# Two dilated-convolution and expert blocks on one core: routing in one pass over 36 tiles, six weight folds and the bias splits moved later, accumulator cleared by tile

**Trace summary.** How to read it: one execution, slowest core, us unless ns; L and a number is a source line. 1 busy time by engine, 2 the same in 40 slices (tenths; PEclk the granted TensorE clock), 3 DMA queues, 4 the chain that set the end, 5 groups by cost and what they waited for, 6 DMA issues and landing times.

```text
span 635.2 us, 16711 instructions
## 1 busy us (share of the span) xinstructions
PE 469.9 (74%) x6007; PEld 412.2 (65%) x6007; DVE 449.4 (71%) x1206; ACT 390.2 (61%) x723; POOL 190.3 (30%) x226
## 2 busy tenths in 40 slices
PE   4699992005999999998955595701299999999964
PEld 3466672004999999998634375600289999999963
DVE  3899559696677777767578279659947777666653
ACT  1326686730777777876558835666057777777743
POOL 9200002004333775433210000200253367733430
PEclk9899997555999999999976697955579999999997
DMA  9933203221111111040220000012111111100008
GB/s 177 265 138 80 70 9 125 79 79 31 29 25 25 46 49 37 24 159 19 82 90 2 0 1 1 1 54 64 53 40 28 25 36 46 45 25 26 23 30 295
DMA packets 37666, 38.62 MB, mean 61 GB/s; under 512 B 5350, under 2 KB 28084, under 8 KB 37588
## 3 DMA queue, kind: packets, MB, share of 16 engines
q1 hardware_dynamic: 31796, 27.69, 15.3%
q0 software_dynamic: 5056, 9.76, 5.6%
q10 hardware_dynamic: 736, 0.11, 0.2%
HBM read 23.09 MB, written 12.09 MB: 55 GB/s over the span
## 4 chain that ended last, share of the span: by engine, by line
PE 63%; DVE 17%; ACT 11%; issue 3%; DMA 3%; POOL 1%; SPq 0%; DVEq 0%; POOLq 0%; ACTq 0%
PE bank L1508 8%; PE bank L1509 7%; PE bank L1510 7%; PE bank L1531 7%; PE bank L1528 7%; PE bank L1527 7%; PE bank L1388 4%; PE bank L1584 3%; PE bank L1462 3%; ACT slab_b L724 2%; ACT orelu L643 2%; PE bank L1429 2%; PE bank L1523 2%; DVE rows L1035 2%; DVE slab_b L1105 2%
## 5 line engine op out<-in xcount | busy, mean ns | idle before, releaser
L698 ACT ACTIVATE slab_c<-bank 128x512 f32<-128x512 f32 x198 | 118.3, 597 | 122.4 <-PE bank L1510 118.7
L1508 PE MATMUL bank<-slab_b,w1hi 128*128 x792 | 146.8, 222 | 8.9 <-issue 3.9
L1178 DVE SCALAR_TENSOR_TENSOR slab_c<-slab_c 128x512 f16<-128x512 f32 x198 | 135.8, 686 | 16.7 <-ACT slab_c L705 10.0
L1509 PE MATMUL bank<-slab_b,w1hi 128*128 x792 | 146.9, 223 | 0.0
L1510 PE MATMUL bank<-slab_b,w1lo 128*128 x792 | 146.9, 223 | 0.0
L499 POOL DMA_INDIRECT land<-routed,inv x72 | 77.7, 1079 | 153.1 <-DVE inv L1122 87.9
L705 ACT ACTIVATE slab_c<-slab_c 128x512 f16<-128x512 f32 x198 | 122.8, 621 | 0.0
L505 POOL DMA_INDIRECT expert_out<-slab_a,inv x72 | 84.4, 1172 | 96.7 <-DVE slab_a L1188 94.9
L1188 DVE SCALAR_TENSOR_TENSOR slab_a<-bank,gates,slab_a 128x128 f32 x198 | 69.1, 349 | 60.8 <-PE bank L1531 59.9
L1527 PE MATMUL bank<-w2hi,slab_c 128*128 x792 | 109.7, 219 | 0.0
L1528 PE MATMUL bank<-w2lo,slab_c 128*128 x792 | 109.7, 219 | 0.0
(11 more groups left out here) (267 smaller groups left out, 855.0 us busy)
## 6 DMA issues: line engine op xcount, KB each, us to landing
routed<-rows SPq DMA_DIRECT2D x8, 612.0 KB, 3.6
slab_c<-expert_out SPq DMA_DIRECT2D x8, 576.0 KB, 5.9
slab_b<-in_x_dram SPq DMA_DIRECT2D x8, 288.0 KB, 6.9
slab_a<-in_x_dram SPq DMA_DIRECT2D x4, 576.0 KB, 8.1
slab_d<-slab_c SPq DMA_DIRECT2D x32, 72.0 KB, 2.0
slab_d<-in_L_ffn_w_dram SPq DMA_DIRECT2D x1, 2048.0 KB
out_dram<-slab_a SPq DMA_DIRECT2D x3, 576.0 KB, 2.9
land<-routed,inv POOLq DMA_INDIRECT x72, 2.8
```

Source lines behind the costliest of these rows:

```text
L698: nc.scalar.activation(ring_h[:, u % 3, :], bank_h[u % 4][:], ACT.Gelu, scale=1.0 / (XS * WS_))\
L1178: STT(out=ring_hlo[:, u % 3, :], in0=ring_h[:, u % 3, :], scalar=HS, in1=ring_hhi[:, u % 3, :], op0=ALU.mult, op1=ALU.subtract).then_inc(h ...
L1508: mm(hv, hi[c], xhi, start=True, stop=False)
L1509: mm(hv, hi[c], xlo, start=False, stop=False)
```

**Starting point.**

- median of 3 runs: 639.23 us (638.95 to 640.55)
- profiled execution, time: 636.95 us
- profiled execution, span: 635.2 us
- PE busy: 469.9 us (74% of the span)
- DVE busy: 449.4 us (71%)
- ACT busy: 390.2 us (61%)
- POOL busy: 190.3 us (30%)
- mean granted clock: 0.866

**Task.**

```python
x = x + _L0_conv_ref(_ln_c(x), ...)       # 4 dilated depthwise branches, mixed, then 1x1 convolution, relu
t = _to_tokens(x)
t = t + _L0_ffn_ref(_ln_t(t), ...)        # 8 experts, 2 per token
x = _from_tokens(t, x)
x = x + _L1_conv_ref(_ln_c(x), ...)       # batch norm, sign, 3x3 grouped convolution, batch norm, prelu
t = _to_tokens(x)
t = t + _L1_ffn_ref(_ln_t(t), ...)

def _ffn_ref(x, gate_w, gate_b, w1, b1, w2, b2):
    gate_logits = flat_x @ gate_w + gate_b
    raw_weights = jax.nn.softmax(gate_logits, axis=-1)
    top_w, top_idx = jax.lax.top_k(raw_weights, 2)
    gate_output = (one_hot * top_w[..., None]).sum(axis=-2)
    h = jax.nn.gelu(jnp.einsum('td,edh->teh', flat_x, w1) + b1, approximate=False)
    expert_out = jnp.einsum('teh,ehd->ted', h, w2) + b2
    combined = jnp.einsum('ted,te->td', expert_out, gate_output)
```

**Patch.** It has four parts.

1. `pick_pairs`, `pair_gates`, ACT's `root` and `exps` run once for all 36 tiles. Their scratch (`logit`, `expd`, `tmp`, `best`) moves into `slab_b`, where the one-hot rows are written later, so `finish_rows` of the last two batches stands ahead of these.
2. The pairs (2, 3), (4, 5) and (6, 7) of the folds of layer 0 leave the tap stage and stand in `route(0)`, on banks 4 and 5. The pair (0, 1) moves ahead of `variance(2)`. Its low halves come after `w2_low_0`.
3. `split_b1` runs per layer: that of layer 0 is the first computing instruction of ACT, that of layer 1 comes after the first folds; on DVE the low half of layer 1 and all of b2 move behind `add_batch(3)`. The staging of the biases moves from `orelu` to `rows` and `land`.
4. POOL clears `acc` one tile behind each gather, and each `add_y` waits for its tile.

```diff
-        bank_prep = banks[6]
+        bank_prep = banks[2]
...
-        bank_w1 = ([banks[k] for k in (7, 6)], [banks[k] for k in (6, 7, 2, 3)])
+        bank_w1 = ([banks[k] for k in (7, 6, 4, 5, 4, 5, 4, 5)], [banks[k] for k in (6, 7, 2, 3)])
...
                     pool.wait_ge(rows_stored[l][n], 32)
                 for i in range(NT):
                     gather(i)
+                    pool.memset(acc[:, i * P:(i + 1) * P], 0.0).then_inc(acc_zero, 1)
                     if i >= BEHIND:
                         scatter(i - BEHIND)
                 for m in range(NT - BEHIND, NT):
```

```diff
 
-                root(l, 0)
                 copy_tokens(l, 3)
+                if l == 0:
+                    for q in (2, 3):
+                        w1_high(0, q)
+                root(l)
                 xn_rows(l, 0)
-                exps(l, 0)
+                exps(l)
                 x_high(l, 0)
-                root(l, 1)
                 xn_rows(l, 1)
                 x_high(l, 1)
-                exps(l, 1)
-                for n in (2, 3):
-                    xn_rows(l, n)
-                    x_high(l, n)
+                xn_rows(l, 2)
+                x_high(l, 2)
+                if l == 0:
+                    for q in (4, 5):
+                        w1_high(0, q)
+                xn_rows(l, 3)
+                x_high(l, 3)
+                if l == 0:
+                    for q in (6, 7):
+                        w1_high(0, q)
...
+            split_b1(0)
             norm_half(0)
-            split_b1()
             norm_half_end(0)
             norm_half(1)
             prepare_0()
             norm_half_end(1)
             for q in (0, 1):
                 w1_high(0, q)
+            split_b1(1)
             bn(0, 0)
             w2_high_0()
-            for q in (2, 3):
-                w1_high(0, q)
             for g in BN_ORDER[0][1:]:
                 bn(0, g)
-            bn(1, BN_ORDER[1][0])
-            for q in (4, 5):
-                w1_high(0, q)
-            for g in BN_ORDER[1][1:]:
+            for g in BN_ORDER[1]:
                 bn(1, g)
-            for q in (6, 7):
-                w1_high(0, q)
             mix_batch(0)
             mix_batch(1)
```

```diff
                 if l == 0:
                     add_batch(3)
+                if l == 0:
+                    b1_low(1)
+                    split_b2()
                 batch_stats(l, 2)
-                pick_pairs(l, 0)
-                pair_gates(l, 0)
+                batch_stats(l, 3)
+                pick_pairs(l)
+                pair_gates(l)
                 finish_rows(l, 0)
-                batch_stats(l, 3)
+                if l == 0:
+                    for q in (2, 3):
+                        w1_low(0, q)
+                rank_tokens(l)
                 finish_rows(l, 1)
-                pick_pairs(l, 1)
-                pair_gates(l, 1)
-                finish_rows(l, 2)
-                rank_tokens(l)
-                finish_rows(l, 3)
...
                 TS(onehot_hi[:, :, 1, :], hit, part[:, 0:1], None, ALU.mult)
+                if l == 0:
+                    for q in (4, 5):
+                        w1_low(0, q)
+                finish_rows(l, 2)
+                finish_rows(l, 3)
+                v.wait_ge(rows_ready[l], NBATCH)
...
+                if l == 0:
+                    for q in (6, 7):
+                        w1_low(0, q)
                 v.wait_ge(start_done, l + 1)
                 link(v.tensor_reduce(start, bank_start, AX.X, ALU.add))
```

In `pick_pairs` only the width changes (`TG` to `NT`), except that the classes are written in two instructions of half the classes each:

```diff
-                TT(cls[:, :, tiles], pair_code[:].unsqueeze(2).to_broadcast([P, NCLS, TG]),
-                   top[:].unsqueeze(1).to_broadcast([P, NCLS, TG]), ALU.is_equal).then_inc(class_ready[l], 1)
...
+                for k in range(2):
+                    c = slice(k * NCLS // 2, (k + 1) * NCLS // 2)
+                    TT(cls[:, c, :], pair_code[:, c].unsqueeze(2).to_broadcast([P, NCLS // 2, NT]),
+                       top[:].unsqueeze(1).to_broadcast([P, NCLS // 2, NT]), ALU.is_equal).then_inc(class_ready[l], 1)
```

On DVE and on TensorE, the call lists and the waits of the folds:

```diff
             centre(0)
+            b1_low(0)
             centre(1)
             variance(0)
-            split_biases()
...
                 divide(q)
-            for q in (0, 1):
-                w1_low(0, q)
             taps_half(0)
-            for q in (2, 3):
-                w1_low(0, q)
             taps_half(1)
-            for q in (4, 5):
-                w1_low(0, q)
             for c in range(FC):
                 w2_low_0(c)
-            for q in (6, 7):
+            for q in (0, 1):
...
-                    pe.wait_ge(w1lo_ready[l], q - n + 1)
-                bank = bank_w1[l][q % n]
+                if l == 0 and q in (2, 3):
+                    pe.wait_ge(tok_ready[0], NGRP)
+                if q >= 4:
+                    pe.wait_ge(w1lo_ready[l], q - 1 if l == 0 else q - 3)
...
+            for q in (0, 1):
+                fold_w1(0, q)
             variance(2)
             variance(3)
-            for q in (0, 1):
-                fold_w1(0, q)
+            pe.wait_ge(setup_dve, 2)
+            pe.wait_ge(setup_act, 1)
             taps(0, 0)
-            for q in (2, 3):
-                fold_w1(0, q)
             taps(1, 0)
-            for q in (4, 5):
-                fold_w1(0, q)
             taps(1, 1)
-            for q in (6, 7):
-                fold_w1(0, q)
             pe.wait_ge(setup_dve, 3)
             pe.wait_ge(setup_act, 1)
             mix_batch(0)
...
             for n in (2, 3):
                 transpose_batch(0, n)
+            for q in (2, 3):
+                fold_w1(0, q)
             pe.wait_ge(zr_ready, NCH)
             pe.wait_ge(or_ready, NCH)
             rank_tokens(0)
+            for q in range(4, E):
+                fold_w1(0, q)
+            pe.wait_ge(w1lo_ready[0], 2)
+            invert(0)
             pe.wait_ge(w1lo_ready[0], E)
-            invert(0)
             experts(0)
```

More of the change, by code:

```diff
@@ new lines, in _, with pick_pairs @@
+            over_t = lambda a: a.unsqueeze(1).to_broadcast([P, NT, E])
+            def pick_pairs(l):
+                TS(rstd[:], mv[:, :, 1], LN_EPS_T, None, ALU.add).then_inc(tvar[l], 1)
+                v.wait_ge(tstd[l], 1)
+                link(v.reciprocal(rstd[:], rstd[:]))
+                link(STT(out=shift[:], in0=mv[:, :, 0], scalar=-1.0, in1=rstd[:], op0=ALU.mult, op1=ALU.mult))
+                TS(shift[:], shift[:], XS, None, ALU.add).then_inc(tok_scale[l], 1)
+                link(TT(logit, tok[:, :, C:ROWW], over_e(rstd[:]), ALU.mult))
+                link(TT(logit, logit, over_t(gate_b[l][:]), ALU.add))
+                link(v.tensor_reduce(top[:], logit, AX.X, ALU.max))
+                TT(logit, logit, over_e(top[:]), ALU.subtract).then_inc(lg_shift[l], 1)
+                v.wait_ge(lg_shift[l], 1)
+                link(STT(out=tmp, in0=logit, scalar=0.0, in1=over_t(rev[:]), op0=ALU.is_equal, op1=ALU.mult))
+                link(v.tensor_reduce(code[:, 0, :], tmp, AX.X, ALU.max))
@@ L1025, in pair_gates @@
                 link(v.reciprocal(red[:], red[:]))
-                link(TT(tmp[:], tmp[:], expd[:], ALU.mult))
+                link(TT(tmp, tmp, expd, ALU.mult))
             def finish_rows(l, n):
-                half = slice(TB * (n % 2), TB * (n % 2) + TB)
+                tiles = slice(TB * n, TB * n + TB)
                 r = rows[:, n % 2]
                 v.wait_ge(xhi_ready[l], n + 1)
-                STT(out=r[:, :, C:ROWW], in0=tmp[:, half], scalar=1.0 / (WS_ * HS), in1=over_e(red[:, half]),
+                STT(out=r[:, :, C:ROWW], in0=tmp[:, tiles], scalar=1.0 / (WS_ * HS), in1=over_e(red[:, tiles]),
@@ L1327, in prepare_0 @@
                 pe.wait_ge(ld_wo, 16)
[L1328 removed]
+                tr(banks[3][:, 0:P], wo_raw, ident[:]).then_inc(prep_t, 1)
                 pe.wait_ge(ld_gate, 64)
```

104 lines of the change are left out of this document (37 added, 67 removed).

**Forecast.** Bounds: a DVE/ACT/TensorE chain at the start, TensorE in taps and experts, DVE in routing. Layer 0 `inv` 15.1 us earlier, layer 1 routing 8.5, clears -0.8: 22.8 us off 639.23 gives 616.4 us, range 612 to 623.

**Outcome.** Change in run time: -3.3%.

The changed kernel took 618.95 us in the median of 4 runs (616.03 to 619.5), the kernel before 639.89 us (638.95 to 640.93) beside it: a ratio of 0.9669, 95% interval [0.9644, 0.9695]. That is 20.9 us gained. The forecast was 616.4 us, with 22.8 us gained and a range of 612 to 623. The profiled execution took 618.7 us (span 616.6 us, mean granted clock 0.869).

What follows compares the result with a forecast made beforehand.

Steps and rivals of the forecast that it cites:

- the forecast window: Start: the last load of the first weights, needed by the first fold pair, lands at 25.3 to 26.6 us.
- `taps(1, 1)` then ends at 53.5 + 6.42 = 59.9: Tap stage: after waiting for ACT's eviction until 53.5 us, `taps(1, 1)` takes its old 6.42 us; mix at 60.0.
- rival B's first term: Low clock after the 3.2 us stand: 4 us of `taps(1, 1)` at half speed, +2; B: 619 to 624, chance 0.22.
- its other terms: Rival B: start's fold pair at low clock, +3; rows store's 0.8 us cover gives 1 more per layer; chance 0.22.
- the rows' store: Layer 1 routing: last rows ready at 439.8 us, store lands 3.6 us after issue, in time for the gathers.
- The likeliest case: Rival A, the whole kernel as worked out: 614 to 619 us, chance 0.62.
- the price per element: Routing pick on DVE: 1.04 ns per element, so an operation over 128x288 takes 0.46 us.
- the missing waits: Routing: one pass over 36 tiles removes the 4.9 and 1.7 us that DVE waited for ACT.
- The bias splits on the path: Layer 0 routing: layer 1 bias and b2 split stand before the statistics on DVE, costing 0.86 + 2.95 us.
- two stand between the three gathers: Start of the experts: two tile clears of 0.20 us delay them by 0.4 us per layer, -0.8 us.
- The third pair of `w1_low`, behind `inv`, delays the unit tables by 1.3 us, which the gathers cover: Layer 0, expert start: the pair's 1.3 us delay is hidden behind the gathers, so it costs nothing.
- the sum: Whole kernel: 15.1 + 8.5 - 0.8 = 22.8 us gained.

Runs made afterwards that it cites:

- with TensorE fed: Changed kernel plus seven surplus matmuls of 128x288, results unused, between `taps(1, 0)` and `taps(1, 1)`: 616.22 us, ratio 0.9644 to the kernel before.
- the run with the other eviction order: Changed kernel with ACT evicting `taps(1, 0)` before the late branch (0, 3): 614.59 us, ratio 0.9606 to the kernel before.
- the early split: Changed kernel with layer 1's bias low half and the b2 split moved from behind `add_batch(3)` to behind `add_batch(0)`: 614.91 us, ratio 0.9610.
- the runs of the changed kernel with a whole clear: Changed kernel with the accumulator cleared in one piece instead of by tile: behind the last transposes 622.43 us, behind the pick (`class_ready`) 617.09 us.
- The repeat of the changed kernel: The changed kernel run again without edit, yardstick of the follow-up runs: 618.85 us, 615.06 to 620.25 over six runs.

**Why the prediction was right, and where it was off.**

**The outcome and the size.** 20.9 us against 22.8, inside the range. The mechanisms stood in the main. Two stages came out longer by the clock (the taps and the middle), and one cover failed, at the start of layer 0's experts. Part of the nearness is luck, as the paragraph on the base says.

**Start up to the taps: right.** The fold pair ran from 25.55 us, its load having landed in the forecast window, `variance(2)` followed at once, and `taps(0, 0)` started at 33.47 (33.3 to 33.7 forecast).

**Taps: right in the wait, wrong in the size.** `taps_half(0)` ended at 52.4 (52.0), TensorE stood for 3.8 us (3.2). The step that failed is "`taps(1, 1)` then ends at 53.5 + 6.42 = 59.9". It kept the full clock across the stand that the same paragraph had found. 8.97 us were measured in its place, and with TensorE fed, 6.48. This is rival B's first term, +2 there, 2.5 measured; its other terms didn't come in the changed kernel: the fold pair ran at full clock and the rows' store was in time. (The fold pair did meet the low clock in the run with the other eviction order.) The earlier trace rows had shown the drop after a stand of 5.1 us, and I gave it 0.22; at 3.8 us it came in all six profiled runs that have this stand, and `taps(1, 1)` took 8.1 to 9.1 us in them; in the five that don't stand as long (0.4 to 1.1 us, or folds in between) it took 6.5. The likeliest case should have carried the 2 us.

**Folds: the gain of the front was credited to them, and is not theirs.** The forecast had 10.3 us at the mix, and in routing 2.6 us of low halves back (beside the 3.8 of the splits). Put back, the folds cost 3.1 us at the mix and save 2.4 of it up to the first experts. What the front keeps is the earlier bias split and the first fold pair in the old gap.

**Routing: right.** Layer 1 gained 8.6 us (8.5), layer 0 5.5 us (5.1) behind the mix. Both the price per element and the missing waits hold: DVE waited for ACT 0.3 us in all of layer 0's routing. The bias splits on the path cost what was put down, and the early split shows that they need not stand there. The single pass had no experiment of its own; its gain is read from the two traces. In layer 1 the only other change ahead of `inv` is the clear, which stalled nothing there.

**The clears: right in the loop. The start of the experts: a cover that failed.** The experts of both layers kept their times within 0.4 us, with 72 clears of 0.22 us between the gathers. The start cost 1.0 and 0.5 us where the forecast had 0.4 per layer, "two stand between the three gathers". In layer 1 the 0.5 is the late first gather and the clears: without both the experts begin 6.8 us after `inv`, with them 7.4. In layer 0 something else sets the pace. "The third pair of `w1_low`, behind `inv`, delays the unit tables by 1.3 us, which the gathers cover" failed: with prompt gathers and no clears between them (the runs of the changed kernel with a whole clear) the experts of layer 0 still begin 7.9 us after `inv`, 0.8 later than before. The clears and the late gather without the pair, in the kernel before, cost the same 0.8 us there, and with the folds back in the taps the experts begin 8.1 us after `inv`. So either alone costs about 0.8 us, taking away one leaves the other, and the two together cost 1.0. Nothing in the trace before showed the late first gather; each clear adds about 0.1 (1.36 us from gather to gather against 1.25 to 1.30). That the old clear stalled DVE by 3.3 us was right and worth more than the start of the experts costs: 2.4 us net, alone.

**The middle: not forecast.** 1.9 us in code that isn't changed, 1.5 of them the convolution at a low clock.

**The base.** The profiled execution of before, 636.95 us, was 2.3 us below the median that the forecast used and 2.9 below the 639.89 beside the result; the one of the changed kernel was 0.25 below its median. Between the traces the gain is therefore 18.3 us, 4.5 short of the sum, which was worked out in the trace; between the medians it is 20.9, 1.9 short. That nearness is in part the luck of which execution of before was profiled. Whether its short convolution belongs to that luck isn't shown: both traces of the old code have it.

**What to carry to other kernels.**

A stand that a change opens on TensorE costs its own length and can then put the matmuls behind it at half clock, here 1.6 to 2.6 us more behind a stand of 3.8 us: price both, look for an order of evictions that avoids the stand, and ask of work that is moved away what stand it filled. A long POOL clear should be placed by the forms of the DVE operations beside it: next to two-input operations and reductions it is free, next to a cast or a `TENSOR_SCALAR` it costs what is left of it.

**What the runs showed of the hardware beyond the forecast.**

- The drop of the clock isn't tied to the stand by a fixed delay. With the same stand of 3.8 us and the same code up to there, the mean granted clock from 52 to 54 us was 0.56, 0.62, 0.67, 0.72, 1.00 and 1.00 in the six executions. In the first three the clock fell within the stand. In the fourth (early bias splits), whose stand ends 1.2 us sooner, at 52.97, it was 1.00 up to 52 us and 0.50 from 53 us on; in the last two it fell only when `taps(1, 1)` had begun. `taps(1, 1)` took 8.1 to 9.1 us in the six. The repeat of the changed kernel spreads over 5.2 us; how much of that comes from this place its single trace can't say.
- A stand of 1.7 to 1.8 us ahead of the first fold was followed by a clock of 0.50 in one execution and of 1.00 in another.
- A cast of 0.3 us that meets a POOL clear took as long as what was left of the clear (3.8 us more), and a 128x36 `TENSOR_SCALAR` 1.8 us more.
- The first gather after POOL's long wait started 0.77 to 0.87 us after `inv` when POOL had run nothing for 110 us or more, and 0.27 to 0.29 us when a clear of 0.2 or 3.9 us stood 23 to 46 us ahead of it.
